# A graph-attention and mixture-of-experts kernel: the adjacency loaded in half strips of 16 KB rows into three buffers

## The edit

The three buffers of half a strip (16 KB per row, 2 MB each) replace the four of a quarter. Half `2 t + h` of the adjacency goes into buffer `(2 t + h) % 3`, as soon as the signs of the half three before it are done; ScalarE still works by quarters. As the buffers repeat after three strips and the parity of a strip after two, the loops of SyncE and ScalarE go over six strips; the other engines keep their loops over two. The third buffer's memory holds, after the adjacency, the ring `xb` and the output blocks `yb`, which had memory of their own. The computation is the same.

```diff
--- before.py
+++ after.py
@@ -18,6 +18,7 @@
 RING = 12
 STORES = 3
 TAIL = 3
+THIRDS = 3
 FOLD = 8
 GROUP = 8
 EPS = 1e-5
@@ -117,8 +118,8 @@
         s2 = sb("s2", [P, NS])
 
 
-        raw_all = sb("raw_all", [P, Q * C], i32)
-        raw = [raw_all[:, q * C:(q + 1) * C] for q in range(Q)]
+        raw_all = sb("raw_all", [P, THIRDS * 2 * C], i32)
+        raw = [[raw_all[:, (2 * b + k) * C:(2 * b + k + 1) * C] for k in range(2)] for b in range(THIRDS)]
         sg = [sb(f"sg{i}", [P, Q, C], f8) for i in range(2)]
         top_word = sb("top_word", [P, Q, TOP])
         rest_word = sb("rest_word", [P, Q * TOP])
@@ -196,7 +197,7 @@
         steps_i = sb("steps_i", [1, 2], i32)
 
 
-        scores = raw_all[:, :].bitcast(f32)
+        scores = raw_all[:, 0:N].bitcast(f32)
         adj_block = sb("adj_block", [P, P], i32)
         dsum = sb("dsum", [P, NS])
         dacc = sb("dacc", [P, D])
@@ -205,13 +206,14 @@
         flag_i = sb("flag_i", [1, 2], i32)
 
 
-        xb = [sb(f"xb{i}", [P, ROW]) for i in range(RING)]
+        free = raw_all[:, N:N + 2 * C].bitcast(f32)
+        xb = [free[:, i * ROW:(i + 1) * ROW] for i in range(RING)]
         xr = [xb[i][:, 0:D] for i in range(2)]
         xnb = [sb(f"xnb{i}", [P, D]) for i in range(2)]
         xTb = [sb(f"xTb{i}", [P, DH, P]) for i in range(2)]
         w1_b = [sb(f"w1_b{i}", [P, H + P]) for i in range(2)]
         hT = [sb(f"hT{i}", [P, P]) for i in range(2)]
-        yb = [sb(f"yb{i}", [P, D]) for i in range(STORES)]
+        yb = [free[:, RING * ROW + i * D:RING * ROW + (i + 1) * D] for i in range(STORES)]
         tok = [sb(f"tok{i}", [P, 1], u32) for i in range(STORES)]
 
 
@@ -247,7 +249,7 @@
         tab_out = [sem(f"tab_out{i}") for i in range(2)]
         mean_out = sem("mean_out")
 
-        raw_in = [sem(f"raw_in{q}") for q in range(Q)]
+        raw_in = [sem(f"raw_in{b}") for b in range(THIRDS)]
         a_sg = sem("a_sg")
         v_top = sem("v_top")
         pe_fold = sem("pe_fold")
@@ -335,6 +337,31 @@
             loop(4, NS - LAG - 2)
             peeled(max(4, NS - LAG - 2), NS + 2)
 
+        def rounds_of_six(eng, step):
+
+            first = LAG + 1
+
+            def peeled(u0, u1):
+                for u in range(u0, u1):
+                    step(u, u % 2, does(u), divmod(u + first, THIRDS))
+
+            def loop(u0, u1):
+                assert u0 % 2 == 0 and (u1 - u0) % 6 == 0
+                with eng.Fori(0, (u1 - u0) // 6) as i:
+                    for c in range(6):
+                        turn, rest = divmod(u0 + first + c, THIRDS)
+                        step(i * 6 + (u0 + c), c % 2, does(u0), (i * 2 + turn, rest))
+            peeled(0, 4)
+            loop(4, NS - LAG - 2)
+            peeled(NS - LAG - 2, NS + 2)
+
+        def half_place(strip, h):
+
+
+            turn, rest = strip
+            n = 2 * rest + h
+            return n % THIRDS, turn * 2 + n // THIRDS
+
         def dense_strips(eng, step):
             with eng.Fori(0, NS // 2) as i:
                 for par in range(2):
@@ -384,18 +411,23 @@
                              x[bass.ds(g * GROUP * P, GROUP * P), :].rearrange("(r p) d -> p r d", p=P)
                              ).then_inc(xg_in[par], 16)
 
-            def load_strip(t, quarters=range(Q)):
-                for q in quarters:
-
-                    sp.wait_ge(a_sg, t * Q + q + 1)
+            def load_half(t, strip, h):
+
+                b, count = half_place(strip, h)
+                if not isinstance(t, int) or t or h:
+                    sp.wait_ge(a_sg, t * Q + 2 * h)
                     sp.nop(nofuse=True)
-                    sp.dma_start(raw[q], adj[bass.ds(t * P, P), q * C:(q + 1) * C]).then_inc(raw_in[q], 16)
+                sp.dma_start(raw_all[:, b * 2 * C:(b + 1) * 2 * C], adj[bass.ds(t * P, P), h * 2 * C:(h + 1) * 2 * C]).then_inc(raw_in[b], 16)
+
+            def load_strip(t, strip):
+                for h in range(2):
+                    load_half(t, strip, h)
 
             def group(g, par, i, behind, ahead):
                 load_group(g, par, i)
-                load_strip(i, range(2 * par, 2 * par + 2))
+                load_half(i, divmod(i, THIRDS), par)
             groups(sp, group)
-            load_strip(LAG)
+            load_strip(LAG, divmod(LAG, THIRDS))
 
             def load_weights(part):
 
@@ -418,13 +450,13 @@
                     at = e // 2 * SPAN + e % 2 * (SPAN - P)
                     sp.dma_start(region[at:at + P, :], pad_row[:, :]).then_inc(pad_out, 16)
 
-            def step(u, par, do):
+            def step(u, par, do, strip):
                 if do.ahead:
-                    load_strip(u + LAG + 1)
+                    load_strip(u + LAG + 1, strip)
                 if isinstance(u, int) and NS - LAG <= u < NS:
                     load_weights(u - NS + LAG)
                     load_pads(u - NS + LAG)
-            rounds(sp, step)
+            rounds_of_six(sp, step)
 
 
             sp.wait_ge(v_flag, 6)
@@ -669,19 +701,20 @@
                 act.nop(nofuse=True)
                 act.activation(xT[r % 2][:, :, :].rearrange("p h n -> p (h n)"), psXn[r % 2][:, 0:D], ACT.Copy).then_inc(a_xT, 1)
 
-            def signs(t, par, q):
-
-                act.wait_ge(raw_in[q], t * 16 + 16)
+            def signs(t, par, q, strip):
+
+                b, count = half_place(strip, q // 2)
+                act.wait_ge(raw_in[b], count * 16 + 16)
                 act.wait_ge(pe_fold, t * 2 + q // 2 + 1)
                 act.nop(nofuse=True)
-                act.activation(sg[par][:, q, :], raw[q], ACT.Sign, bias=minus_half[:, 0:1],
+                act.activation(sg[par][:, q, :], raw[b][q % 2], ACT.Sign, bias=minus_half[:, 0:1],
                                saturate=False).then_inc(a_sg, 1)
 
             def group(g, par, i, behind, ahead):
                 for r in range(GROUP):
                     transposes(g * GROUP + r, r)
                     if r % 4 == 2:
-                        signs(i, i % 2, 2 * par + r // 4)
+                        signs(i, i % 2, 2 * par + r // 4, divmod(i, THIRDS))
             groups(act, group)
 
             def attention_sum(w, par):
@@ -719,27 +752,27 @@
             for u in range(2):
                 count_tail(u, u)
             for q in range(Q):
-                signs(LAG, 0, q)
-
-            def step(u, par, do):
+                signs(LAG, 0, q, divmod(LAG, THIRDS))
+
+            def step(u, par, do, strip):
                 if do.post:
                     attention_sum(u - 1, 1 - par)
                 if do.prepare:
                     count_tail(u + 2, par)
                 if do.ahead:
-                    signs(u + LAG + 1, 1 - par, 0)
+                    signs(u + LAG + 1, 1 - par, 0, strip)
                 if do.place:
                     transposes2(u - 2)
                 if do.ahead:
-                    signs(u + LAG + 1, 1 - par, 1)
+                    signs(u + LAG + 1, 1 - par, 1, strip)
                 if do.attend:
                     softmax_exp(u)
                 if do.post:
                     elu_exp(u - 1)
                 if do.ahead:
-                    signs(u + LAG + 1, 1 - par, 2)
-                    signs(u + LAG + 1, 1 - par, 3)
-            rounds(act, step)
+                    signs(u + LAG + 1, 1 - par, 2, strip)
+                    signs(u + LAG + 1, 1 - par, 3, strip)
+            rounds_of_six(act, step)
 
             act.wait_ge(v_flag, 6)
             flag = act.value_load(flag_i[0:1, 0:1], min_val=0, max_val=4 * P)
```

## What the kernel has to compute

```python
def _L0_gnn_ref(h, adj, W, a):          # h = layernorm(x)
    Wh = h @ W
    a1, a2 = (a[:Fout, 0], a[Fout:, 0])
    e = (Wh @ a1)[:, None] + (Wh @ a2)[None, :]
    e = jnp.where(e > 0, e, ALPHA * e)
    e = jnp.where(adj > 0, e, MASK_VAL)
    attention = jax.nn.softmax(e, axis=1)
    return jax.nn.elu(attention @ Wh)

def _L0_ffn_ref(x, router_w, router_b, W1, b1, W2, b2):   # 32 experts, 256 -> 64 -> 256
    xf = x.reshape(-1, D)
    idx = jnp.argmax(xf @ router_w.T + router_b, axis=-1)
    h = jax.nn.relu(jnp.einsum('nd,ndh->nh', xf, jnp.take(W1, idx, axis=0)) + jnp.take(b1, idx, axis=0))
    out = jnp.einsum('nh,nhd->nd', h, jnp.take(W2, idx, axis=0)) + jnp.take(b2, idx, axis=0)
    return jax.nn.relu(out).reshape(x.shape)

x = x + _L0_gnn_ref(_layernorm(x), adj, W, a)
x = x + _L0_ffn_ref(_layernorm(x)[None], ...)[0]
```

## Where the time went without the edit

| | before |
|---|---|
| time, median of 3 runs | 1205.04 us (1203.47 to 1206.24) |
| time of the profiled execution | 1202.45 us |
| span of its trace | 1200.7 us |
| busy, share of the span: PE / DVE / ACT / POOL | 71% / 74% / 60% / 55% |
| HBM read and written | 343.67 MB, 32.05 MB |
| adjacency loads | 256 of 1024 KB |
| chain that ended last, by engine | DMA 23%, PE 21%, issue 20%, DVE 19%, POOL 14% |

### Its profile

How to read it: one execution, slowest core, us unless ns; L and a number is a source line. 1 busy time by engine, 2 the same in 40 slices (tenths; PEclk the granted TensorE clock), 3 DMA queues, 4 the chain that set the end, 5 groups by cost and what they waited for, 6 DMA issues and landing times.

```text
span 1200.7 us, 24518 instructions
## 1 busy us (share of the span) xinstructions
PE 856.7 (71%) x3976; PEld 564.5 (47%) x4016; DVE 889.3 (74%) x4330; ACT 719.3 (60%) x1083; POOL 658.7 (55%) x700
## 2 busy tenths in 40 slices
PE   3877737777777777767767777766777775558895
PEld 2555424444454444544444444444445443446674
DVE  5777538888888888778777888878877885555563
ACT  1444647776777666766676677666667641136663
POOL 3555455656565565555556655555555555326664
PEclk9999968888888887888888889888888886669998
DMA  6777789999999999999899999999999998135552
GB/s 225 258 273 272 257 317 401 357 359 358 366 353 357 360 344 358 347 336 359 328 348 345 362 362 349 343 339 354 351 360 338 347 231 192 31 96 168 170 171 61
DMA packets 103146, 357.33 MB, mean 298 GB/s; under 512 B 28054, under 2 KB 54639, under 8 KB 70337
## 3 DMA queue, kind: packets, MB, share of 16 engines
q1 hardware_dynamic: 74658, 296.79, 70.1%
q0 software_dynamic: 27712, 60.06, 14.4%
q10 hardware_dynamic: 736, 0.05, 0.0%
HBM read 343.67 MB, written 32.05 MB: 313 GB/s over the span
## 4 chain that ended last, share of the span: by engine, by line
DMA 23%; PE 21%; issue 20%; DVE 19%; POOL 14%; DVEq 1%; ACT 1%; POOLq 0%; another core or an unknown queue 0%; ACTq 0%; SPq 0%
DMA G_all<-wh_table,idx 13%; POOL G_all L572 10%; DMA regions<-x,posu 7%; PE psF L1462 5%; PE psO L1527 5%; PE psO L1647 2%; PE psW L1451 2%; POOL regions L594 2%; DVE top_word L848 2%; POOL out_x L634 1%; DMA out_x<-yb,tok 1%; DVE st L924 1%; POOL rs L530 1%; DVE xn L942 1%; PE psL L1636 1%
## 5 line engine op out<-in xcount | busy, mean ns | idle before, releaser
L677 ACT ACTIVATE sg<-raw_all,minus_half 128x2048 fp8e4<-128x2048 int32 x256 | 503.5, 1990 | 4.2 <-DMA raw_all<-in_adj 4.1
L572 POOL DMA_INDIRECT G_all<-wh_table,idx x384 | 402.2, 1047 | 133.5 <-issue 128.3
L1462 PE MATMUL psF<-sg,fold_w 128*128 128x512 fp8e4 x1024 | 311.3, 459 | 8.0 <-DVE top_word L848 1.7
L594 POOL DMA_INDIRECT regions<-x,posu x64 | 67.4, 1053 | 234.8 <-DVE idx L1007 127.0
L1527 PE MATMUL psO<-G_all,diag 128*128 128x256 f32 x640 | 179.5, 434 | 20.5 <-DVE diag L1072 20.0
L1462 PEld LDWEIGHTS psF<-sg,fold_w 128*128 128x128 fp8e4 x1024 | 110.0, 115 | 142.1 <-issue 79.0
L1527 PEld LDWEIGHTS psO<-G_all,diag 128*128 128x128 f32 x640 | 135.4, 221 | 42.2 <-issue 22.2
L1513 PE MATMUL psW<-slot_s,to_row 128*128 128x11 f32 x128 | 27.2, 287 | 177.1 <-DVE slot_s L1043 177.1
L707 ACT ACTIVATE pr<-ee,nmx 128x16 f32<-128x16 f32 x64 | 19.7, 307 | 181.2 <-DVE nmx L1063 181.2
L1513 PEld LDWEIGHTS psW<-slot_s,to_row 128*128 128x128 f32 x128 | 22.9, 224 | 190.4 <-issue 190.4
L848 DVE MAX8 top_word<-psF 128x8 f32<-128x256 f32 x256 | 103.2, 426 | 11.1 <-remote 5.5
(11 more groups left out here) (213 smaller groups left out, 1724.8 us busy)
## 6 DMA issues: line engine op xcount, KB each, us to landing
raw_all<-in_adj SPq DMA_DIRECT2D x256, 1024.0 KB, 7.3
xb<-regions SPq DMA_DIRECT2D x84, 130.0 KB, 2.1
wh_table<-G_all POOLq DMA_DIRECT2D x8, 1040.0 KB, 10.4
x_sb<-in_x SPq DMA_DIRECT2D x8, 1024.0 KB, 5.7
G_all<-wh_table,idx POOLq DMA_INDIRECT x384
regions<-pad_row SPq DMA_DIRECT2D x32, 130.0 KB
x_sb<-in_L_ffn_W SPq DMA_DIRECT2D x4, 512.0 KB
x_sb<-in_L_ffn_W SPq DMA_DIRECT2D x8, 256.0 KB
```

Of the source, the lines that this page charges most:

```text
L572: pool.indirect_dma_start(out=G[par][:, k, :], out_offset=None, in_=table[:, :], in_offset=bass.IndirectOffsetOnAxis(ap=idx[par][:, k:k + ...
L594: pool.indirect_dma_start(out=region[:, :], out_offset=bass.IndirectOffsetOnAxis(ap=posu[par][:, 0:1], axis=0), in_=x1[par][:, :], in_offs ...
L677: act.activation(sg[par][:, q, :], raw[q], ACT.Sign, bias=minus_half[:, 0:1], saturate=False).then_inc(a_sg, 1)
L1462: pe.matmul(words, fold_w[:, j, :], sg[par][:, 2 * h:2 * h + 2, j * WORDS:(j + 1) * WORDS], start=(j == 0), stop=False)
```

## A guess before measuring

The prediction saw DMA engines 0.95 to 0.97 busy from 280 to 960 us, with little idle transfer capacity, and rounds waiting on gathers and scatters. It summed 1205 - 5 + 12 = 1212 us, range 1190 to 1242.

## Timing with the edit

The edit cost 0.72% of the run time.

| | before | after |
|---|---|---|
| time, median of 25 runs each | 1203.91 us | 1211.81 us |
| ratio after / before | | 1.0072, 95% interval 1.0054 to 1.0089 |
| time of the profiled execution | 1202.45 us | 1215.18 us |
| span of its trace | 1200.7 us | 1213.3 us |

The kernel became 0.7% slower, some 8 us. The two profiled executions lie 12.6 us apart in span, more than the medians, so single microseconds of the traces are not to be trusted one by one.

The account below looks back on a forecast made before the run.

Parts of the forecast that it names:

- gain of 5 us: Adjacency stream: loads running 6 MB instead of 4 MB ahead and 16 KB rows together save 5 us.
- loss of 12 us: Gathers in the rounds: sharing engines with longer adjacency packets makes them land later, costing VectorE 12 us.
- The buffers can remove at most the 4 us that ScalarE waits, plus some 6 us of traffic.: Adjacency loads: running further ahead removes at most ScalarE's 4.1 us wait, plus 6 us from 2 MB more on board.
- A gather lands up to 1.4 us later behind packets that take twice as long; a fifth of the bound is lost, 12 us.: Rounds: adjacency packets go from 0.36 to 0.71 us, delaying gathers in 39 rounds; bound 55 us, about a fifth taken.
- 16 KB rows save some 4 ns a packet, an estimated 5 us.: Adjacency stream: fewer, longer packets save some 4 ns each, under 1% of the stream, an estimated 5 us.
- The blocks laid over the third buffer and the longer loops move nothing on the path.: Reused buffer memory and longer loops: claimed no effect on the path, so no time was counted.
- The pace is really set by transfers with gaps between them, and the deeper queue closes them, near 1190 us.: Rival over 800 us: deeper queue closes half the 3 to 5% idle share, ending near 1190 us; faster had chance 0.35.

## Review

### Why the prediction was right in its number and wrong in its terms

The prediction was 1212 us, slower by 0.6%; measured were 1211.81 us, slower by 0.72% (0.54 to 0.89%). It was a sum of a gain of 5 us and a loss of 12 us. Priced with the three buffers in place, both terms were far too small (measured 15 and 23 us), and that their errors nearly cancelled was luck.

**Main cause.** The change joins a gain and a larger loss. With the same three half buffers, but every half moved as two transfers of 1 MB in 8 KB rows, the kernel took 1186.28 us, ratio 0.9879 to the kernel before: the buffering gives 1.2%, some 15 us. The change as made has the ratio 1.0072, so the 16 KB rows in one transfer of 2 MB cost 1.0072 / 0.9879 = 1.0195, about 23 us (18 to 28 by the intervals). One transfer of 2 MB in 8 KB rows gave 0.9963, which puts some 13 us on the length of the rows and some 10 us on moving the half in one piece. The granted clock doesn't explain this: it was 0.861 on average over the executions of after, and 0.858 in both the 8 KB kernel with two transfers and the kernel before beside it.

**The price depends on the buffers.** In the old 4 MB, refilled by halves, 8 KB rows in two transfers gave 0.9984 and 16 KB rows in one gave 1.007: there the long rows in one piece cost some 10 us (5 to 16), and adding the third buffer to them gained nothing (1.007 against 1.0072). So the third buffer pays only with short rows, and the split into 15 and 23 us holds for one order of the steps. In the other order the sum is -2 us for the joint refill, +10 us for the rows, and 0 for the third buffer.

**"The buffers can remove at most the 4 us that ScalarE waits, plus some 6 us of traffic."** This step failed. It looked for the gain at the consumer of the adjacency. Six quarter buffers alone (6 MB, refilled one by one) indeed gave nothing that can be measured: ratio 0.9985 (0.9961 to 1.001). What it left out is that the change also refills two quarters at once. That alone, in 4 MB, gave nothing either (0.9984, 0.9951 to 1.0017). ScalarE then waited 223.8 us for the adjacency from 240 to 970 us; the gathers, though, came sooner. With depth and joint refill together ScalarE doesn't wait, the gathers come sooner, and the kernel gains 1.2%.

The table has one profiled execution per row, rounds 5 to 58, in us. The landing is that of a round's last gather, from its issue; the interval is that between two starts of slot_s, VectorE's first step on the gathered rows, once per round; the spread is the standard deviation; the packet is the mean time of 8 KB of adjacency (a packet of 8 KB or half of one of 16 KB) in ns; the last column is what VectorE waited for gathered and scattered rows from 240 to 970 us.

```
                                     landing       interval      packet  waits
                                     mean  spread  mean   spread
before                               6.40   0.67   13.86   0.74    356   52.9
six quarters, 8 KB rows              6.43   0.66   13.91   0.90    355   51.8
4 MB refilled by halves, 8 KB rows   6.06   0.72   13.76   0.72    337   26.6
4 MB refilled by halves, 16 KB, one  6.05   1.58   13.78   1.46    336   51.4
three halves, 8 KB, two transfers    5.46   0.72   13.45   0.77    341   28.1
three halves, 8 KB, one transfer     5.59   0.98   13.68   1.11    345   28.1
the same, 16 KB, one; start 8 KB     5.74   1.54   13.84   1.19    339   41.2
after: three halves, 16 KB, one      5.86   1.54   13.97   1.23    341   51.6
```

Why a joint refill makes gathers land sooner was not tried further. One thing goes with it in every row of the table: 8 KB of adjacency took 336 to 345 ns where two quarters were refilled together, and 355 to 356 ns where they were refilled one by one.

**"A gather lands up to 1.4 us later behind packets that take twice as long; a fifth of the bound is lost, 12 us."** The direction held, and so did the path: against the same buffers with short rows in two transfers, VectorE's waits for gathered and scattered rows rose by 23.5 us, from 28.1 to 51.6, about the price of 23 us. But the mean landing did not get later by 1.4 us. Against those buffers it rose by 0.4 us, and against before it even fell. What rose is the spread, from 0.7 to 1.5 us. In stretches, rounds alternate between 12.5 and 15.0 us, where the mean with short rows is 13.45. In after VectorE waited for gathered rows in 29 of the 54 rounds, which took 14.88 us on average; the other 25 took 12.92 us, though their last gather had landed 2.8 us before it was needed. So a late landing lengthens its round, and an early one shortens it no further than the other work allows. The term was sized as a share of a mean delay and came out at 12 us; the whole price of the long rows and the single piece is 23 us with these buffers.

That the spread is what costs is read from these traces, not shown by a run that changed it alone, and two rows speak against it as the whole cause. In 4 MB the spread rose from 0.72 to 1.58 us and the waits from 26.6 to 51.4, yet the mean interval stayed at 13.76 and 13.78 us. And one transfer of 2 MB in 8 KB rows was 10 us slower than two of 1 MB with the same waits of 28.1 us.

The Trainium skill, page "DMA: Bandwidth & Descriptors", section "Queues, rings and completion order", says that each engine takes turns between its queues packet by packet. By that rule a small transfer waits for one packet of the other queue at each turn, and longer packets make that wait coarser. The gathers agree with it in part: with 2 MB in one transfer, 16 KB rows in place of 8 KB raised the spread of their landings from 0.98 to 1.54 us. The start of the kernel does not bear it out: TensorE's wait for the router's bias ends at 13.4 us in after and at 11.3 us with 8 KB rows in two transfers, but with one 2 MB transfer in 8 KB rows it ends at 13.4 us as well. At that place the size of the transfer counts and not the length of the row.

**"16 KB rows save some 4 ns a packet, an estimated 5 us."** No such gain is seen in the mean. With equal buffers and refill by halves, an 8 KB packet took 341 ns on average in the rounds and half of a 16 KB packet 341 ns. The medians, 309 ns for 8 KB and 611 for 16 KB, do differ by some 7 ns for each pair of short packets. The step's own numbers make 4 us and not 5: each of the 16 engines has some 1024 packets fewer to move.

**"The blocks laid over the third buffer and the longer loops move nothing on the path."** Nothing contradicts it: from the last slot_s to the end of the kernel it took 169.9 us before and 170.1 us after. It was not tried by itself.

**"The pace is really set by transfers with gaps between them, and the deeper queue closes them, near 1190 us."** This rival had the size of the gain that is there with short rows, 1186 us, at 364 GB/s from 400 to 600 us instead of 346. Its mechanism isn't what the traces show: the engines' share there was 0.96 against 0.95, so hardly a gap was closed, and 8 KB took 341 ns instead of 356. A deeper queue by itself gave 353 GB/s at a share of 0.96 and no time. In the change as made the gaps grew: the share fell to 0.92.

**What stays open.** With 8 KB rows only up to the start of the rounds the time was 1200.7 us (0.9998, 0.9969 to 1.0027), some 9 us less than after, and the trace shows 3.9 us of that by the sixth round. How much of the price of the long rows is paid at the start is therefore not settled. Between the profiled executions of after and of the kernel with short rows in two transfers most lies in the rounds: of the 33.8 us between their spans, 4.2 are there by the sixth round and 28.4 come from there to the sixtieth. The split of the 23 us into 13 and 10 compares ratios from different chips, and so does the price of 10 us in the 4 MB. Why the third buffer gained nothing with long rows was not tried.

### What to carry to other kernels

When a large stream shares the DMA engines with small transfers on the critical path, ask how evenly the small ones land and not only how late: here other work set a floor of some 12.3 us to a round, and early landings were not paid back. A bundle of depth, refill in larger units and longer rows should be priced part by part, and in more than one order, as the parts need not add up; here 1 MB transfers in 8 KB rows with the same buffers gave 1.2%, and the bundle with 16 KB rows lost 0.7%. A prediction that lands on its number can still have its terms wrong, which only the run with one part undone shows.

### What the runs showed of the hardware

Splitting a 2 MB load by partitions (0 to 63 and 64 to 127) instead of by columns made the whole kernel 49% slower (1771.21 us against 1186.28 on the same chip): with all engines full the core moved 214 GB/s from 400 to 600 us, against 348 for the same 16 KB rows over 128 partitions, and a 16 KB packet took 1222 ns on average instead of 682.

The Trainium skill, page "SBUF — State Buffer", section "Door 1: The DMA port swizzle (why `[64,N]` ≈ `[32,N]`)", states that partitions 0 to 63 reach only eight of the sixteen ports. By that rule such a transfer can have half the rate of all ports. The trace agrees roughly: 214 GB/s are 61% of 348, and a packet took 1.8 times as long.

In the rounds 8 KB of adjacency took 336 to 345 ns in every kernel that refilled two quarters at a time over all 128 partitions, in one transfer or two, and 355 to 356 ns in the two that refilled quarter by quarter, before and with six quarter buffers. The cause is open.
